# Row-tiled chunk decays and z projections, chunk steps regrouped one chunk ahead, and the weight set-up moved to GpSimd

## Chip, cores and metric

The kernel runs on all 8 NeuronCores of one Trainium2 chip. The batch of 64 images is split, 8 images a core, and the cores do not talk to each other. The metric is device time in microseconds (us) of the slowest core. All trace rows below are from core 4 of one profiled execution.

## What is computed

Three layers on x of shape (64, 64, 32, 32), each added to its input (cut from the reference):

```python
# 1: a diagonal LSTM over 63 anti-diagonals of the 32x32 image
gates = stos_w[:, :, 0] @ shifted(h) + stos_w[:, :, 1] @ h + stos_b + itos_w @ column + itos_b
i, g, f, o = split(gates, 4)
c_new = sigmoid(f) * c + sigmoid(i) * tanh(g)
h_new = c * sigmoid(o)                      # from the old c
# 2: two state-space blocks (forward, backward) on the 1024 tokens of each image
z, xbc, dt = split(x @ in_proj)             # then conv, silu, softplus(dt)
Lmat = exp(segsum(dt * A))
Y_diag = (C B^T * Lmat) @ (x * dt)
state  = decay * state + B^T (decayed x);   Y_off = C @ state * exp(cumsum)
y = rmsnorm((Y_diag + Y_off + x * D) * silu(z)) @ out_proj
# 3: mixture of 8 experts, top 2, on layer-normed tokens
```

## The kernel before

**Recurrence.** 63 steps (`DIAGS`). In each, TensorE adds for every gate a bias (bf16, `WB`), the input part (`XN`) and two state parts (`H`) with 64x64 tiles: 56 matmul records a step, all from L424, each with its weight load. ScalarE takes the sigmoid of the output gate (L785), of forget and input gates (L788), and the tanh (L789). VectorE computes h (L1056), forget times c (L1059), input times g in two halves (L1064) and the new c (L1067). GpSimd adds h to the image (L1336, `resid_done`). TensorE begins step n once c of step n-2 is there (`c_ready`) and its state part once h of step n-1 is. From step 36 on, VectorE does one operation of `setup_weights` (L1018 to L1042) behind each c.

**Pairs of images.** The rest works on 4 pairs of images in turn (`pairs`): `front` (projections), `chunks`, and `late` (normalisation, output projection, experts). The late work of a pair lies inside the front of the next one, placed by the table `SCHED`; only the last pair has its late work alone at the end. During `chunks` of a pair, the load, layer norm and transposes of the next pair are slipped in between quarters of the chunk steps (`begin(behind, quarter)`, `BEHIND`). The last pair has nothing to slip in.

**Front.** 40 fills, each a matmul group into one of 4 PSUM banks that ScalarE or VectorE then reads (`fill`, `fills`, `FB`). Fills 12 to 19 are z: `wz` times the tokens, L513, with the weights of one direction in rows 0 to 63 and of the other in rows 64 to 127 and zeros in the rest; ScalarE's Silu reads them (L836). Before fill 9 ScalarE writes `U` (L851), four copies of the row sums, each masked to the 32 rows of its stream.

**Chunks.** A pair makes 4 streams q (2 directions e by 2 images), 32 partition rows each, and 8 chunks k of 128 tokens. For one chunk TensorE does

- `decays` (L672, L674): for each q an outer sum into bank q, then a mask in two column halves; ScalarE takes its exponential into `LMS` (L962)
- `scores` (L685): C times B of each stream into bank 4, in two halves e; the second waits for the first (`g_half`) since both write that bank. VectorE multiplies `LMS` by them (L1290, `m_done`)
- `outputs` (L697 within the chunk, L702 from the state carried in), into banks 6 and 7
- `states` (L712), the chunk's own state

and VectorE then adds the skip (L1298, `y_skip`) and updates the state (L1307, `st_done`). `LMS` has two buffers. GpSimd prepares decayed x (L1384) and gates y (L1400). Everything waits on semaphores written by hand; the order on each engine is that of the code.

Of the kernel before, what the change touches and what calls it, by code (L numbers as in the profile page):

```python
# [8 lines left out]
ALU = mybir.AluOpType  # L9
# [107 lines left out]
def build(nc, d, out):  # L117
    with ExitStack() as ctx:
# [13 lines left out]
        cols, acol, ones_di = sb("cols", [P, C_END]), sb("acol", [P, 1]), sb("ones_di", [P, C])  # L132
        biasrow, ones_bf = sb("biasrow", [P, 2 * NE], BF16), sb("ones_bf", [P, Q], BF16)
# [18 lines left out]
        def carve(n):  # L152
# [36 lines left out]
        U = carve(NST * T // 2).bitcast(BF16).rearrange("p (q t) -> p q t", q=NST)  # L189
# [36 lines left out]
        rec_loaded, bias_loaded, w_loaded, setup_step, bias_step, acol_done = (  # L226
            sem(n) for n in ("rec_loaded", "bias_loaded", "w_loaded", "setup_step", "bias_step", "acol_done"))
# [28 lines left out]
        u_done = signal("u_done", NST)  # L256
# [9 lines left out]
        y_mm, st_mm, st_done = signal("y_mm", NST * NCH), signal("st_mm", 2 * NCH), signal("st_done", NST * NCH)  # L266
# [27 lines left out]
        SETUP = 16  # L294
# [36 lines left out]
        SETUP_FROM = 36  # L331
# [74 lines left out]
        def _(pe):  # L406
# [21 lines left out]
            for n in range(DIAGS):  # L428
# [4 lines left out]
                if n >= 2:  # L433
                    pe.wait_ge(c_ready, n - 1)
# [4 lines left out]
                for two in GATE_ORDER:  # L439
                    for g in two:  # L440
                        tiles(n, 0, g, XN[:, a:a + (WD - 1) * (inside - 1) + 1:WD - 1, :], G4 * inside, False, False)
# [10 lines left out]
            pe.wait_ge(setup_step, SETUP)  # L452
# [40 lines left out]
            def fill(t, j):  # L493
                what, b, u, e = fills[j]
                if j >= FB:
                    await_(pe, read_by[j - FB][0], t, read_by[j - FB][1])
# [15 lines left out]
                elif what == "z":  # L512
                    ins = mm(o, wz[:, e, :], xs[:, c0 + e:c0 + e + HALF], start=True, stop=True)  # L513
                elif what == "e":
                    await_(pe, u_done, t, 2 * e + b + 1)
                    ins = mm(o, sele[:, 2 * e + b, :], U[:, 2 * e + b, us], start=True, stop=True)
# [148 lines left out]
            def decays(t, k):  # L665
# [4 lines left out]
                for q in range(NST):  # L670
                    c = chunk(q, k)
                    mm(ps[:, q, :], U[:, q, Q * c:Q * c + Q], V[:, c, :, :], start=True, stop=False, skip_group_check=True)  # L672
# [16 lines left out]
            def outputs(t, k, e):  # L689

                c, bank = chunk(2 * e, k), 6 + e
                for q in (2 * e, 2 * e + 1):
                    ys = slice(Q * (q % 2), Q * (q % 2) + Q)
                    await_(pe, m_done, t, NST * k + q + 1)
                    for h in range(HEADS):
                        hs = slice(32 * h, 32 * h + 32)
                        ins = mm(ps[hs, bank, ys], XDT[:, q, c, hs], LMS[k % 2][:, q, h, :], start=True, stop=k == 0,  # L697
                                 skip_group_check=True, tile_position=(0, 32 * h))
                    if k:
                        for h in range(HEADS):  # L700
                            hs = slice(32 * h, 32 * h + 32)
                            ins = mm(ps[hs, bank, ys], ST[hs, q, :], ED[hs, q, Q * c:Q * c + Q], start=False,  # L702
                                     stop=True, skip_group_check=True, tile_position=(32 * h, 32 * h))
                    ins.then_inc(y_mm.sem, 1)

            def states(t, k, e):

                c, bank = chunk(2 * e, k), 6 + e
                for q in (2 * e, 2 * e + 1):
                    for h in range(HEADS):  # L710
                        hs, c0 = slice(32 * h, 32 * h + 32), 2 * Q + HD * (q % 2)
                        ins = mm(ps[hs, bank, c0:c0 + HD], BTOK[:, q % 2, c, e, :], XDEC[:, k % 2, q, hs],  # L712
                                 start=True, stop=True, skip_group_check=True, tile_position=(0, 32 * h))
# [7 lines left out]
            def chunks(t, before, behind):  # L721
# [4 lines left out]
                scores(t, 0, 0)  # L726
                decays(t, 0)
                scores(t, 0, 1)
                for k in range(NCH):
                    if k + 1 < NCH:  # L730
                        decays(t, k + 1)
                    if k:
                        await_(pe, y_skip, t, 2 * k)
                        await_(pe, st_done, t, NST * k)
                        if k == 1:
                            for way in ce_done:
                                await_(pe, way, t, 2)
                    elif before is not None:
                        await_(pe, outs_done, before, 2)
                    await_(pe, xdec_done, t, 2 * k + 2)  # L740
                    outputs(t, k, 0)
                    begin(behind, 4 * k)
                    states(t, k, 0)
                    begin(behind, 4 * k + 1)
                    outputs(t, k, 1)
                    if k + 1 < NCH:
                        scores(t, k + 1, 0)
                    begin(behind, 4 * k + 2)
                    states(t, k, 1)
                    if k + 1 < NCH:  # L750
                        scores(t, k + 1, 1)
# [8 lines left out]
        def _(act):  # L760
# [30 lines left out]
            act.wait_ge(setup_step, SETUP)  # L791
# [53 lines left out]
            def own_rows(t, before):  # L845
# [54 lines left out]
            def norm_square_late(t, ahead):  # L900
                if ahead is not None:
                    await_(act, u_done, ahead, NST)
# [51 lines left out]
            def chunks(t, before, behind):  # L954
                for k in range(NCH):
                    for q in range(NST):
                        await_(act, seg_mm, t, NST * k + q + 1)
                        if k >= 2:
                            await_(act, y_mm, t, NST * (k - 2) + q + 1)
                        elif k == 0 and before is not None:  # L960
                            await_(act, scaled, before, NUNIT)
                        do(LMS[k % 2][:, q, :, :], ps[:, q, :].rearrange("p (h t) -> p h t", h=HEADS), ACT.Exp, bias=0.0).then_inc(exp_done.sem, 1)  # L962
                        for f in SQUARES.get(4 * k + q, ()):
# [8 lines left out]
        def _(dve):  # L972
# [41 lines left out]
            def setup_weights():  # L1014
                dve.wait_ge(w_loaded, W_ALL)
                for e in range(2):
                    for j in range(2):
                        yield tt(wc[:, e, j, :], cw[:, e, j, :], wxbc[:, e, :], ALU.mult).then_inc(setup_step, 1)  # L1018
                for e in range(2):
                    yield ts(wout[:, e, :], wout[:, e, :], col(C_NW + e), None, ALU.mult).then_inc(setup_step, 1)  # L1020
                yield cp(ident_bf[:], ident[:]).then_inc(setup_step, 1)
                yield cp(sele[:], selef).then_inc(setup_step, 1)
                for e in range(2):
                    yield cp(mask[:, e, :, :], maskraw[:, e:e + 1, :].to_broadcast([P, HEADS, MB])).then_inc(setup_step, 1)

                yield nc.vector.memset(shares[:], 0.0).then_inc(setup_step, 1)
                yield nc.vector.memset(half[:], -0.5).then_inc(setup_step, 1)
                yield cp(share_of[:], share_of_f).then_inc(setup_step, 1)
                yield cp(bpart[:, 0, :], brow).then_inc(bias_step, 1)
                dve.wait_ge(bias_step, 1)  # L1030
                yield tt(brem, brow, bpart[:, 0, :], ALU.subtract).then_inc(bias_step, 1)
                dve.wait_ge(bias_step, 2)
                yield cp(bpart[:, 1, :], brem).then_inc(bias_step, 1)
                dve.wait_ge(bias_step, 3)
                yield tt(brow, brem, bpart[:, 1, :], ALU.subtract).then_inc(bias_step, 1)
                dve.wait_ge(bias_step, 4)
                yield cp(bpart[:, 2, :], brow).then_inc(bias_step, 1)
                dve.wait_ge(bias_step, 5)
                yield ts(biasrow[:], bpart[:, 0, B_RT:B_END], col(C_S), None, ALU.mult).then_inc(setup_step, 1)
                for m in (1, 2):  # L1040
                    dve.wait_ge(setup_step, SETUP - 3 + m)
                    yield stt(biasrow[:], bpart[:, m, B_RT:B_END], col(C_S + m), biasrow[:], ALU.mult, ALU.add).then_inc(setup_step, 1)  # L1042

            setup = setup_weights()
            for n in range(DIAGS):
# [22 lines left out]
                if n >= SETUP_FROM:  # L1068
                    next(setup, None)
# [457 lines left out]
```

## Time and profile before

| | |
|---|---|
| median of 3 runs | 718.0 us (717.88 to 719.28) |
| the profiled execution | 719.08 us, span of core 4 717.0 us |
| span of the 8 cores | 711.0 to 717.0 us |
| TensorE busy | 602.4 us, 84% |
| VectorE busy | 457.5 us, 64% |
| ScalarE busy | 335.9 us, 47% |
| GpSimd busy | 189.6 us, 26% |

The stages on core 4: loads and group norm to 38.3 us, the recurrence to 146.1, the first front to 211.8, then four times `chunks` (57 us, the last 55) with three fronts of some 73 us between, and the last late part from 656.5 to 717.0. A time in a row is from the start of the span. A busy TensorE is one with a matmul in flight by the profile's model, so it says nothing on how many tiles of the array work.

### The profile page before, as it was taken

Reading aid. Unit: us, or ns where it says so; the run is one execution under the profiler, and the core shown is the slowest. Engines: PE = TensorE matmul, PEld = TensorE weight load, DVE = VectorE, ACT = ScalarE, POOL = GpSimd, SP = SyncE. Lnnn points to the kernel's source line nnn. Section 1 sums busy time; section 2 is a strip of 40 time slices with the busy share of each in tenths; the row PEclk is TensorE's granted clock in tenths of the full one; section 3 lists DMA queues with packets and bytes.
Section 4 is the critical chain, followed back from the end, with each engine's and each line's share of the span. In section 5 each row is a group of like instructions: output and inputs, shape, how many; then the busy total and the mean of one; then the engine's idle time right before and its main releaser. Section 6 shows DMA issues by size and latency. Waiting matters only on the chain.

```text
span 716.9 us, 19755 instructions; the slowest of 8 cores (711.0 to 717.0 us)
## 1 busy us (share of the span) xinstructions
PE 602.4 (84%) x8516; PEld 329.9 (46%) x8516; DVE 457.5 (64%) x1019; ACT 335.9 (47%) x647; POOL 189.6 (26%) x255
## 2 busy tenths in 40 slices
PE   0089997738979999899999998999999899998257
PEld 0077776622455543464545344455534454553142
DVE  0758888535457665767676485776757587663544
ACT  0244444245753559660445877243578633334100
POOL 0101232100543430612533033243311523441100
PEclk9999999757999999979999998999999889999659
DMA  8100001110401000520110052010004111000021
GB/s 231 65 3 5 4 5 49 37 42 16 102 1 31 3 2 1 117 59 1 30 32 2 2 117 59 2 31 2 2 2 100 39 39 30 3 3 2 0 59 30
DMA packets 10023, 24.39 MB, mean 34 GB/s; under 512 B 2360, under 2 KB 5584, under 8 KB 8912
## 3 DMA queue, kind: packets, MB, share of 16 engines
q1 hardware_dynamic: 8400, 21.57, 12.4%
q10 hardware_dynamic: 1536, 1.55, 0.8%
q8 instruction: 67, 1.10, 0.7%
q14 instruction: 20, 0.16, 0.1%
HBM read 6.87 MB, written 3.67 MB: 15 GB/s over the span
## 4 chain that ended last, share of the span: by engine, by line
PE 63%; DVE 19%; ACT 9%; issue 5%; ACTq 2%; DMA 1%; DVEq 0%; POOLq 0%; POOL 0%
PE ps L511 6%; PE ps L697 6%; PE ps L702 5%; PE ps L672 5%; PE ps L685 5%; PE ps L424 5%; PE ps L612 4%; PE ps L513 4%; PE ps L674 4%; PE ps L531 4%; DVE sb_work L1064 3%; PE ps L596 3%; PE ps L506 3%; PE ps L712 2%; PE ps L457 2%
## 5 line engine op out<-in xcount | busy, mean ns | idle before, releaser
L962 ACT ACTIVATE sb_work<-ps 128x512 f32<-128x512 f32 x128 | 71.6, 596 | 85.2 <-PE ps L674 85.1
L424 PE MATMUL ps<-sb_work 64*64 64x4 f32 (+31 forms) x3024 | 87.3, 256 | 4.4 <-issue 4.4
L1290 DVE TENSOR_TENSOR sb_work<-sb_work,ps 128x512 f32<-128x512 f32 x128 | 79.9, 680 | 3.8 <-PE ps L685 3.8
L1400 POOL TENSOR_TENSOR sb_work<-sb_work 128x256 f32<-128x256 f32 x64 | 46.5, 726 | 130.7 <-DVE sb_work L1298 130.7
L424 PEld LDWEIGHTS ps<-sb_work 64*64 64x64 f32 x3024 | 75.2, 147 | 7.1 <-issue 4.8
L1298 DVE SCALAR_TENSOR_TENSOR sb_work<-sb_work,sb_cols,ps 128x256 f32<-128x256 f32 x64 | 30.7, 480 | 65.3 <-PE ps L712 65.3
L1349 POOL TENSOR_TENSOR sb_work<-sb_work,sb_hdelta 128x512 bf16<-128x512 f32 x32 | 37.3, 1200 | 112.0 <-DVE sb_work L1136 112.0
L1384 POOL TENSOR_TENSOR sb_work<-sb_work 128x256 f32<-128x256 f32 x64 | 45.4, 732 | 46.3 <-DVE sb_work L1169 46.3
L511 PE MATMUL ps<-sb_work,sb_wc 128*128 128x512 f32 x128 | 57.3, 597 | 0.0
L697 PE MATMUL ps<-sb_work 128*32 128x128 f32 x1024 | 52.6, 284 | 3.1 <-DVE sb_work L1290 3.1
L1239 DVE TENSOR_TENSOR sb_work<-sb_work,ps 128x512 f32<-128x512 f32 x64 | 41.1, 683 | 21.7 <-PE ps L596 21.7
L672 PE MATMUL ps<-sb_work 128*128 128x512 bf16 x128 | 49.8, 389 | 0.2
L1336 POOL TENSOR_TENSOR sb_work<-sb_work 128x4 f32<-128x4 f32 (+31 forms) x63 | 22.6, 358 | 101.9 <-DVE sb_work L1056 101.9
L702 PE MATMUL ps<-sb_work 32*32 32x128 f32 x896 | 47.8, 283 | 0.0
L685 PE MATMUL ps<-sb_work 32*128 32x128 f32 x256 | 45.2, 296 | 2.5 <-DVE sb_work L1169 2.5
L457 PE MATMUL ps<-sb_ident,sb_work 128*128 128x128 f32 x128 | 24.5, 339 | 22.6 <-DVE sb_work L1100 18.8
L836 ACT ACTIVATE sb_work<-ps,sb_cols 128x512 f32<-128x512 f32 x48 | 31.2, 683 | 16.8 <-PE ps L511 14.6
L513 PE MATMUL ps<-sb_work,sb_wz 128*128 128x512 f32 x64 | 34.2, 686 | 5.7 <-ACT sb_work L836 5.7
L685 PEld LDWEIGHTS ps<-sb_work 32*128 32x128 f32 x256 | 33.0, 185 | 12.6 <-issue 5.6
L674 PE MATMUL ps<-sb_mask,sb_ident_bf 128*64 128x256 bf16 x256 | 38.4, 297 | 0.0
L511 PEld LDWEIGHTS ps<-sb_work,sb_wc 128*128 128x128 f32 x128 | 23.4, 189 | 31.6 <-issue 30.9
L898 ACT ACTIVATE sb_work<-ps 128x512 f32<-128x512 f32 x8 | 4.8, 597 | 69.3 <-PE ps L612 69.3
(171 smaller groups left out, 1065.6 us busy)
## 6 DMA issues: line engine op xcount, KB each, us to landing
sb_work<-sb_work SPq DMA_DIRECT2D x48, 256.0 KB, 4.7
out<-sb_work SPq DMA_DIRECT2D x8, 256.0 KB, 3.2
sb_work<-t_scratch SPq DMA_DIRECT2D x3, 512.0 KB, 4.1
sb_work<-in_x SPq DMA_DIRECT2D x4, 256.0 KB, 7.7
sb_work<-in_x ACTq DMA_DIRECT2D x4, 256.0 KB, 6.5
t_scratch<-sb_work SPq DMA_DIRECT2D x1, 768.0 KB, 5.0
sb_reset<-in_reset SPq DMA_DIRECT2D x1, 512.0 KB, 7.7
sb_work<-in_share_of SPq DMA_DIRECT2D x1, 512.0 KB, 7.9
```

Of the source, the lines that this page charges most:

```text
L424: ins = mm(to, w, rhs[rows], start=start, stop=stop, skip_group_check=True, tile_position=(C * h, C * (h ^ GATE_AT[g][3])))
L511: ins = mm(o, wc[:, e, jj, 0:DI], xs[:, a:a + HALF], start=jj == 0, stop=jj == 1)
L513: ins = mm(o, wz[:, e, :], xs[:, c0 + e:c0 + e + HALF], start=True, stop=True)
L672: mm(ps[:, q, :], U[:, q, Q * c:Q * c + Q], V[:, c, :, :], start=True, stop=False, skip_group_check=True)
L674: ins = mm(ps[m:m + MB, q, :].rearrange("p (h t) -> p h t", h=HEADS)[:, :, m:m + MB], ident_bf[:, m:m + MB], mask[:, q // 2, :, :], start= ...
L685: ins = mm(ps[:, 4, Q * q:Q * q + Q], BCS[p0:p0 + 32, b, Q * c:Q * c + Q], C4[p0:p0 + 32, q, Q * c:Q * c + Q], start=True, stop=True, tile ...
L697: ins = mm(ps[hs, bank, ys], XDT[:, q, c, hs], LMS[k % 2][:, q, h, :], start=True, stop=k == 0, skip_group_check=True, tile_position=(0, 3 ...
L702: ins = mm(ps[hs, bank, ys], ST[hs, q, :], ED[hs, q, Q * c:Q * c + Q], start=False, stop=True, skip_group_check=True, tile_position=(32 * ...
L962: do(LMS[k % 2][:, q, :, :], ps[:, q, :].rearrange("p (h t) -> p h t", h=HEADS), ACT.Exp, bias=0.0).then_inc(exp_done.sem, 1)
L1290: tt(LM[:, q, :, :], LM[:, q, :, :], ps[:, 4, Q * q:Q * q + Q].unsqueeze(1).to_broadcast([P, HEADS, Q]), ALU.mult).then_inc(m_done.sem, 1)
L1384: tt(hv(XDEC[:, k % 2, 2 * e:2 * e + 2, :]), hv(XDT[:, 2 * e:2 * e + 2, c, :]), ZT[:, c, 2 * e:2 * e + 2, HEADS:2 * HEADS].unsqueeze(3).to ...
L1400: tt(SZ[:, qs, cs], SZ[:, qs, cs], XC[:, qs, cs], ALU.mult).then_inc(yg_done.sem, 1)
```

## The change

- `decays`: the four outer sums use only their stream's 32 rows (`tile_position` at row 0, 32, 64, 96) and stand together, each into its own bank; the masks follow together. `U` is then one array of all rows, written by one ScalarE operation with the summed columns `ucol`.
- z fills: each uses its 64 rows; the two directions stand one behind the other, and only the first waits, for both banks.
- chunk steps: `outputs` is split into `within` (all four q) and `carried` (all four q), `states` stands between them, `scores` runs two chunks and `decays` three chunks ahead; VectorE multiplies chunk k+1 before it does the skip and states of chunk k; ScalarE's slipped-in work moves by one chunk so that it keeps its place.
- recurrence: h lists the wait for c first; TensorE's first two gates of a step wait for `c_part` instead of `c_ready`, each half's input part directly behind its bias.
- set-up: 18 operations on GpSimd, one in every second step from step 4; 4 small ones (`row_step`) stay on VectorE, behind the last step, and TensorE, ScalarE and GpSimd wait for them.

```diff
+                    if n >= 2:
+                        pe.wait_ge(*((c_part, 3 * (n - 1)) if two == GATE_ORDER[0] else (c_ready, n - 1)))
...
-                if j >= FB:
-                    await_(pe, read_by[j - FB][0], t, read_by[j - FB][1])
+                if j >= FB and (what != "z" or e == 0):
+                    ahead = j - FB + (what == "z")
+                    await_(pe, read_by[ahead][0], t, read_by[ahead][1])
...
-                    ins = mm(o, wz[:, e, :], xs[:, c0 + e:c0 + e + HALF], start=True, stop=True)
+                    rows = slice(C * e, C * e + C)
+                    ins = mm(o, wz[rows, e, :], xs[rows, c0 + e:c0 + e + HALF], start=True, stop=True,
+                             skip_group_check=True, tile_position=(rows.start, 0))
...
-                    mm(ps[:, q, :], U[:, q, Q * c:Q * c + Q], V[:, c, :, :], start=True, stop=False, skip_group_check=True)
+                    mm(ps[:, q, :], U[rows, Q * c:Q * c + Q], V[rows, c, :, :], start=True, stop=False, skip_group_check=True,
+                       tile_position=(rows.start, 0))
+                for q in range(NST):
...
                 if e:
                     await_(pe, g_half, t, k + 1)
+                elif k:
+                    await_(pe, m_done, t, NST * k)
...
+                    for q in range(NST):
+                        within(t, k, q)
+                    await_(pe, xdec_done, t, 2 * k + 2)
+                    for e in range(2):
+                        states(k, e)
...
+                        for q in range(NST):
+                            carried(k, q)
...
+                    if k + 2 < NCH:
+                        for e in range(2):
+                            scores(t, k + 2, e)
                     begin(behind, 4 * k + 2)
...
+                    if k + 3 < NCH:
+                        decays(t, k + 3)
...
-                for q in range(NST):
-                    do(U[:, q, :], REM, ACT.Identity, scale=col(C_UA + q), bias=col(C_UB + q)).then_inc(u_done.sem, 1)
+                do(U, REM, ACT.Identity, scale=ucol[:, 0:1], bias=ucol[:, 1:2]).then_inc(u_done.sem, 1)
...
+                for q in range(NST):
+                    times_scores(0, q)
                 for k in range(NCH):
-                    await_(dve, g_mm, t, k + 1)
                     for q in range(NST):
+                        if k + 1 < NCH:
+                            times_scores(k + 1, q)
...
+                        if k:
+                            await_(dve, y_mm, t, 2 * (k - 1) + e + 1)
+                        else:
+                            await_(dve, st_mm, t, e + 1)
...
+                if n >= SETUP_FROM and n % 2 == 0:
+                    next(setup, None)
```

TensorE in the steady chunks. Before, one chunk step read as follows (`L697` and `L702` are `outputs`, `L712` `states`, `L685` `scores`, `L672` and `L674` `decays`):

```order
L672 MATMUL ps<-sb_work 128x512 [waits exp_done]
L674 MATMUL ps<-sb_mask,sb_ident_bf 64x4x64 x2
L697 MATMUL ps<-sb_work 32x128 [waits xdec_done,m_done,st_done,y_skip]
L697 MATMUL ps<-sb_work 32x128 x3
L702 MATMUL ps<-sb_work 32x128 x4
L697 MATMUL ps<-sb_work 32x128 [waits m_done]
L712 MATMUL ps<-sb_work 32x32 x8
L685 MATMUL ps<-sb_work 128x128 x2
L685 MATMUL ps<-sb_work 128x128 [waits g_half]
```

These are the kinds of row in their order; L672 with L674 stands four times, and L697 with L702 four times, with `scores` and `states` between the halves. Now the same engine has (`L706` `within`, `L726` `states`, `L715` `carried`, `L694` `scores`, `L677` and `L681` `decays`):

```order
L706 MATMUL ps<-sb_work 32x128 [waits m_done,st_done,y_skip]
L706 MATMUL ps<-sb_work 32x128 x3
L706 MATMUL ps<-sb_work 32x128 [waits m_done]
L726 MATMUL ps<-sb_work 32x32 [waits xdec_done]
L726 MATMUL ps<-sb_work 32x32 x15
L715 MATMUL ps<-sb_work 32x128 x16
L694 MATMUL ps<-sb_work 128x128 [waits m_done]
L694 MATMUL ps<-sb_work 128x128 [waits g_half]
L677 MATMUL ps<-sb_work 128x512 [waits exp_done]
L677 MATMUL ps<-sb_work 128x512 x3
L681 MATMUL ps<-sb_mask,sb_ident_bf 64x4x64 x8
```

What alternated now stands in blocks, and `scores` has a new wait, for VectorE's products of the chunk before it. VectorE at the start of `chunks`: before,

```order
L1290 TENSOR_TENSOR sb_work<-sb_work,ps 128x512 [waits exp_done,g_mm]
L1290 TENSOR_TENSOR sb_work<-sb_work,ps 128x512 [waits exp_done] x3
L1298 SCALAR_TENSOR_TENSOR sb_work<-sb_work,sb_cols,ps 128x2x128 [waits st_mm]
L1305 COPY sb_work<-ps 128x32 x2
```

and now (`L1284` the products, `L1302` the skip, `L1309` the first state)

```order
L1284 TENSOR_TENSOR sb_work<-sb_work,ps 128x512 [waits exp_done,g_mm]
L1284 TENSOR_TENSOR sb_work<-sb_work,ps 128x512 [waits exp_done] x3
L1302 SCALAR_TENSOR_TENSOR sb_work<-sb_work,sb_cols,ps 128x2x128 [waits st_mm]
L1309 COPY sb_work<-ps 128x32 x2
```

where the first two rows stand twice, so the products of chunk 1 come before the skip of chunk 0. TensorE in a step of the recurrence, before and then now:

```order
L424 MATMUL ps<-sb_ones_bf,sb_work 64x128 [waits c_ready]
L424 MATMUL ps<-sb_ones_bf,sb_work 64x128 x7
L424 MATMUL ps<-sb_work 64x28 x8
L424 MATMUL ps<-sb_work 64x128 [waits h_ready]
L424 MATMUL ps<-sb_work 64x128 x15
```

```order
L426 MATMUL ps<-sb_ones_bf,sb_work 64x128 [waits c_part]
L426 MATMUL ps<-sb_ones_bf,sb_work 64x128 x3
L426 MATMUL ps<-sb_work 64x28 x4
L426 MATMUL ps<-sb_ones_bf,sb_work 64x128 [waits c_ready]
L426 MATMUL ps<-sb_work 64x128 [waits h_ready]
L426 MATMUL ps<-sb_work 64x128 x15
```

Half of the bias and input part no longer waits for the new c.

## Rows read from the trace of the kernel before

In a row of Rows 1, after the stretch and its length, stand the busy us (and the number of instructions) of TensorE, its weight loads, VectorE, ScalarE and GpSimd, then the granted TensorE clock (1.00 is 2.4 GHz, 0.50 is 1.2 GHz), the DMA share and GB/s.

**Rows 1.** Busy time in stretches: recurrence, third and last `chunks`

```profile
38.30:146.10 107.80, 92.68 (x3528) 78.57 (x3528) 81.88 (x332) 44.52 (x188) 22.32 (x62) 0.95 0.06 17
...
471.40:528.50 57.10, 56.31 (x930) 29.38 (x932) 39.96 (x91) 27.65 (x49) 23.73 (x33) 1.00 0.05 11
601.60:656.50 54.90, 53.29 (x896) 27.40 (x896) 34.08 (x81) 21.09 (x36) 22.98 (x32) 0.97 0.05 12
```

**Rows 2.** The chain that ended last: start, duration, work; a steady chunk step

```profile
499.07 0.35 PE ps L702 x8
499.42 0.36 PE ps L697 x8
...
500.13 0.64 PE ps L685 x4
...
501.66 0.32 PE ps L672
501.98 0.23 PE ps L674 x2
...
508.36 0.32 PE ps L672
```

**Rows 3.** The same chain in chunk 0, which has no L702

```profile
477.89 0.12 PE ps L712 x16
478.01 0.44 PE ps L697 x16
```

**Rows 4.** Timeline of the last `chunks`, VectorE and ScalarE

```profile
637.53 2.25 ACT L962 ACTIVATE sb_work<-ps 128x512 f32<-128x512 f32 x4 [3.63 <-PE ps L674]
...
643.07 0.48 DVE L1298 SCALAR_TENSOR_TENSOR sb_work<-sb_work,sb_cols,ps 128x256 f32<-128x256 f32 x1 [1.38 <-PE ps L712]
643.47 0.40 DVE L1307 SCALAR_TENSOR_TENSOR sb_work<-sb_work,ps 128x32 f32<-128x32 f32 x2
...
643.78 2.48 DVE L1290 TENSOR_TENSOR sb_work<-sb_work,ps 128x512 f32<-128x512 f32 x4
```

**Rows 5.** Timeline, end of the last `chunks`; then its stretch 652:653, clock fourth

```profile
651.31 0.52 PE L697 MATMUL ps<-sb_work 128*32 128x128 f32 x8 [0.98 <-DVE sb_work L1290]
...
652.00:653.00 1.00, 1.00 (x20) 0.50 0.00 0
```

**Rows 6.** h in the recurrence, then the timeline of one step

```profile
L1056 DVE TENSOR_TENSOR sb_work<-sb_work,ps x63: 158/287/290, 40.4 to 145.9; 128x128 f32<-128x128 f32 x32, 128x124 f32<-128x124 f32 x1, 128x120 f32<-128x120 f32 x1, 128x116 f32<-128x116 f32 x1
...
82.57 0.29 DVE L1067 TENSOR_TENSOR sb_work<-ps,sb_work 128x128 f32<-128x128 f32 x1
...
82.92 0.31 PE L424 MATMUL ps<-sb_ones_bf,sb_work 64*64 64x128 bf16 x8 [0.15 <-DVE sb_work L1067]
...
83.06 0.29 DVE L1056 TENSOR_TENSOR sb_work<-sb_work,ps 128x128 f32<-128x128 f32 x1 [0.20 <-DVE sb_work L1067]
```

**Rows 7.** Two waits of the weight loads late in the recurrence

```profile
123.31 0.44 PEld L424 LDWEIGHTS ps<-sb_work 64*64 64x64 f32 x24 [1.12 <-issue]
...
127.03 0.21 PEld L424 LDWEIGHTS ps<-sb_work 64*64 64x64 f32 x8 [0.91 <-issue]
```

**Rows 8.** A c with a set-up operation and the h behind it, VectorE

```profile
104.65 0.27 DVE L1067 TENSOR_TENSOR sb_work<-ps,sb_work 128x108 f32<-128x108 f32 x1
104.84 0.35 DVE L1018 TENSOR_TENSOR sb_wc<-sb_work 128x192 f32<-128x192 f32 x1
105.13 0.27 DVE L1056 TENSOR_TENSOR sb_work<-sb_work,ps 128x104 f32<-128x104 f32 x1
```

**Rows 9.** GpSimd's copy of 1024 elements, whole run: count, busy us, mean ns

```profile
L1394 POOL COPY sb_work<-sb_work 128x1024 f32<-128x1024 f32 x4 | 4.1, 1032 | 0.0
```

**Rows 10.** Timeline of the second front: ScalarE's U, TensorE's z, ScalarE's Silu

```profile
293.14 4.62 ACT L851 ACTIVATE sb_work<-sb_work,sb_cols 128x1024 bf16<-128x1024 f32 x4
...
302.16 7.12 PE L513 MATMUL ps<-sb_work,sb_wz 128*128 128x512 f32 x12 [1.90 <-ACT sb_work L836]
...
306.55 0.60 ACT L836 ACTIVATE sb_work<-ps 128x512 f32<-128x512 f32 x1 [1.11 <-PE ps L513]
```

More of the change, by code:

```diff
@@ L687, in scores, with within, carried, states @@
                 ins.then_inc((g_mm if e else g_half).sem, 1)
[L689 to L703, printed above, removed]
+            def within(t, k, q):
+                c, bank, ys = chunk(q, k), 6 + q // 2, slice(Q * (q % 2), Q * (q % 2) + Q)
+                await_(pe, m_done, t, NST * k + q + 1)
+                for h in range(HEADS):
+                    hs = slice(32 * h, 32 * h + 32)
+                    ins = mm(ps[hs, bank, ys], XDT[:, q, c, hs], LMS[k % 2][:, q, h, :], start=q % 2 == 0, stop=k == 0,
+                             skip_group_check=True, tile_position=(0, 32 * h))
+                ins.then_inc(ya_mm.sem, 1)
+            def carried(k, q):
+                c, bank, ys = chunk(q, k), 6 + q // 2, slice(Q * (q % 2), Q * (q % 2) + Q)
+                for h in range(HEADS):
+                    hs = slice(32 * h, 32 * h + 32)
+                    ins = mm(ps[hs, bank, ys], ST[hs, q, :], ED[hs, q, Q * c:Q * c + Q], start=False,
+                             stop=True, skip_group_check=True, tile_position=(32 * h, 32 * h))
+                if q % 2:
                     ins.then_inc(y_mm.sem, 1)
-            def states(t, k, e):
+            def states(k, e):
                 c, bank = chunk(2 * e, k), 6 + e
@@ L725, in chunks @@
                 await_(pe, c4_done, t, C4_ALL)
[L726 removed]
                 decays(t, 0)
[L728 removed]
+                for e in range(2):
+                    scores(t, 0, e)
+                decays(t, 1)
+                for e in range(2):
+                    scores(t, 1, e)
+                decays(t, 2)
                 for k in range(NCH):
[L730 to L731 removed]
                     if k:
@@ L734, in chunks @@
                         await_(pe, st_done, t, NST * k)
+                    elif before is not None:
+                        await_(pe, outs_done, before, 2)
+                    for q in range(NST):
+                        within(t, k, q)
+                    await_(pe, xdec_done, t, 2 * k + 2)
+                    for e in range(2):
+                        states(k, e)
+                    begin(behind, 4 * k)
+                    if k:
                         if k == 1:
@@ L737, in chunks @@
                                 await_(pe, way, t, 2)
[L738 to L743, printed above, removed]
+                        for q in range(NST):
+                            carried(k, q)
                     begin(behind, 4 * k + 1)
-                    outputs(t, k, 1)
-                    if k + 1 < NCH:
-                        scores(t, k + 1, 0)
+                    if k + 2 < NCH:
+                        for e in range(2):
+                            scores(t, k + 2, e)
                     begin(behind, 4 * k + 2)
-                    states(t, k, 1)
-                    if k + 1 < NCH:
-                        scores(t, k + 1, 1)
+                    if k + 3 < NCH:
+                        decays(t, k + 3)
                     begin(behind, 4 * k + 3)
@@ L954, in chunks @@
             def chunks(t, before, behind):
-                for k in range(NCH):
+                for k in range(NCH + 1):
                     for q in range(NST):
[L957 to L963, printed above, removed]
+                        if k < NCH:
+                            await_(act, seg_mm, t, NST * k + q + 1)
+                            if k >= 2:
+                                await_(act, ya_mm, t, NST * (k - 2) + q + 1)
+                            elif k == 0 and before is not None:
+                                await_(act, scaled, before, NUNIT)
+                            do(LMS[k % 2][:, q, :, :], ps[:, q, :].rearrange("p (h t) -> p h t", h=HEADS), ACT.Exp, bias=0.0).then_inc(exp_done.sem, 1)
+                        quarter = 4 * (k - 1) + q
+                        for f in SQUARES.get(quarter, ()):
                             f(t)
                         if behind is not None:
-                            for f in BEHIND.get(4 * k + q, ()):
+                            for f in BEHIND.get(quarter, ()):
                                 f(behind, t)
```

116 lines of the change are left out of this document (58 added, 58 removed).

## The prediction

> **What bounds the kernel now.** I read the cores first, then busy time by stretch, then the chain of waits, then the timeline inside one chunk step, one recurrence step and one front. In the third `chunks` TensorE is busy 56.3 of 57.1 us, in the last 53.3 of 54.9; VectorE 40.0 and 34.1, ScalarE 27.7 and 21.1 [rows 1]. So this stage, 226 us of the 719, is TensorE's. The recurrence takes 107.8 us with TensorE at 92.7 and VectorE at 81.9: no engine is full, and h starts every (145.9 - 40.4) / 62 = 1.70 us [rows 1, 6], so it is a loop of waits. The fronts are mixed.
>
> The chain shows that what fills TensorE in a chunk is not all streaming. Its steady step lasts 508.36 - 501.66 = 6.70 us. L697 and L702, which alternate, take 0.36 and 0.35 each, but L697 twice in a row behind L712 takes 0.44 for two, 0.22 each [rows 2, 3]. The 0.14 between is paid where the tile shape changes. By the Trainium skill ("TensorEngine Tiling (Array Packing)", Key Properties) changing the tiling mode drains TensorE; the 0.14 agrees with that. `decays` is 4 times 0.32 and 0.23 = 2.20 [rows 2].
>
> **Chunk steps.** TensorE's new step, from those rows:
> - `within`: 0.36 + 3 x 0.22 = 1.02. `carried` the same 1.02, taking L702 to pack like L697 (equal alone). Before, the four pairs were 2.84.
> - `states`: no change of shape before them, 2 x 0.12 = 0.24 [rows 3].
> - `decays`: one outer sum takes 0.32, of which about 0.11 is the change of shape and 0.21 the 512 columns, so four on separate rows 0.32 if they overlap; a mask is 0.23, of which some 0.12 is the change of shape, so four take 0.12 + 4 x 0.11 = 0.56. With 0.32 that is 0.88 instead of 2.20. No row here has four row tiles alone side by side; L702 on the diagonal (eight records of 128 fp32 columns in 0.35) is the nearest and overlaps. If they don't overlap, four cost 0.32 + 3 x 0.21 = 0.95, step 1.51.
> - `scores`: 2 x 0.64 [rows 2] and now a bare wait of the second half for the first, which `states` used to cover. Unknown: 0 to 0.3; I take 0.12, so 1.40.
>
> Sum 4.56 against 6.70. VectorE per chunk: 2.48 for the products and 2 x (0.48 + 0.40), 4.24 [rows 4]. The pieces lie in two phases. While TensorE does `within`, `states`, `carried` (2.28), VectorE does the products of the next chunk (2.48); `scores` then waits for them. While TensorE does `scores` and `decays` (2.28), VectorE does skip and states (1.76), for which the next `within` waits. VectorE starts its products some 0.8 before TensorE's `within`, so a steady step is 4.6.
>
> A whole stage, for the last pair, by the same pieces from its first matmul: `decays` 0.9, `scores` to 2.3, products of chunk 0 to 4.9, `scores` of chunk 1 (they wait for the products) to 6.4, `decays` 7.3: the first `within`, where it used to start at 5.9. Chunk 0 has no `carried`: the second `within` at 11.1. Four full steps to 29.5; two without `decays`, set by VectorE, to 37.6; the last ends at 39.9 and the first gating behind it at 40.9. Before, that was 54.9: 14 us less. For the first three pairs VectorE also has 40.0 - 34.1 = 5.9 us of the next pair's norm [rows 1]. Its mean waits for ScalarE, which waits for a transpose; the square and the exponentials (2.25 for four [rows 4]) follow, and `decays` behind them wait: step 2 takes about 8, not 4.6 (VectorE's first two products 1.2, mean and centring 2.6, square 1.1, exponentials 2.3, `decays` 0.9), and steps 4 and 5 hold the other half of the norm, 3.3 together. Counted like the last stage that is 39.9 + 3.4 + 3.3, and 2 for the transposes and the projection of the next pair that close it: near 48.6 instead of 57.1, 8.5 less.
>
> **The clock takes some back.** In the last `chunks` TensorE waited 0.98 us at 650.3, and the granted clock stood at 0.50 soon after, with L697 at 0.52 instead of 0.43 and slower yet behind it [rows 5]. The new order has such waits: 0.7 and 1.2 in the prologue, some 2 in each of the last two steps, and those behind the norm. One fall costs what half the clock adds to about 3 us of matmuls, 1.5 at most. I take two a stage, less where VectorE hides them: 2.5 for each of the first three, 3 for the last. So 3 x 6 + 11 = 29 us.
>
> **Fronts.** At full clock two fp32 records of 128 columns a tile take 0.22 [rows 3], so one of 512 takes 0.44, and a z fill of two 0.88. A z pair now costs the same 0.88 if its halves overlap (6 fills took 7.12, more than 6 x 0.88, with a part at half clock [rows 10]). ScalarE's Silu of 0.60 had waited 1.11 for TensorE; eight of them at about 0.62 are 5.0 and become the bound. In the first front z ran at TensorE's pace, 8 x 0.88 = 7.0; with the first pair's 0.2 still to wait, 1.8 less. In the others ScalarE stands before z for the norm of the pair before, whose chain does not change, and TensorE waited 1.90 for it [rows 10]; only the last six fills gain: 1.2 each. U in one operation frees ScalarE for 3.4 of 4.6 us, but it then waits for the same norm: nothing. Fronts: 1.8 + 3 x 1.2 = 5.4. The Trainium skill says of this ("TensorEngine Tiling (Array Packing)", PSUM Bottleneck) that after tiling, the copy out of PSUM can become the limit; for z I count on that.
>
> **Recurrence.** h started 0.49 behind c, 0.20 of it after c had ended, though both are VectorE's own [rows 6]. Carried by h itself, this wait can cost between nothing and the same 0.20. The second loop (TensorE's end, sigmoid, forget, input, c, TensorE's bias) loses half the bias and input part, about 0.12 a step. The step goes by the slower of the two loops, so over the 40 steps with much work I count 0 to 0.15 each, 0 to 6 us, and for the last 15 nothing, because there TensorE stops for 0.91 and 1.12 us with no partner at 127.03 and 123.31, one stop each 3.7 us [rows 7]. Two loads in the row above and 112 records a step make that about every 256 records. In the full steps 256 records last 2.29 x 1.70 = 3.9 us, so these stops may be hidden just there and come out when the step shortens. The Trainium skill ("Runtime: NRT & Kernel Launch", Instruction fetch mechanics) says that instructions come in blocks of 256 and that crossing a boundary is mostly hidden; by that sentence the full 6 would come. By the rows I take 3.
>
> Set-up: an operation on VectorE began 0.19 after c, inside the gap before h, and h still came 0.48 behind c [rows 8]. So taking it away is worth 0. On GpSimd the largest is about 1.03 [rows 9] beside an idle 85 of 108 us [rows 1], and h only needs the residual of two steps before: 0. The four small operations left behind the last h cost about 0.2 each; the transposes and the table load wait for them: 0.6 more. Recurrence: 3 - 0.6 = 2.4.
>
> **Sum:** 29 + 5.4 + 2.4 = 36.8 of 719.1, the profiled execution. The median of the runs is 1.1 below that: 718.0 - 36.8 = 681.
>
> **Rivals.**
> - *All loops tighten and the clock holds.* For it: in the third `chunks` TensorE also waited, 57.1 - 56.3 = 0.8 us in all, and the clock stayed at 1.00 for the whole stretch [rows 1]. Chunks 39.5, fronts 6.5, recurrence 6: 666. With the chunk waits shorter still, 660. Chance 0.12.
> - *Row tiles do not run beside each other.* `decays` costs 1.51, the step 5.2 instead of 4.6: 0.6 for six steps in four stages, 14 us back, and z's 5.4 too: 700. The products L697 overlap only by columns, so no row excludes it. Chance 0.1.
> - *Slower: the clock.* If the steady step, now with a short wait in each phase, runs at 1.2 GHz, its 3.7 us of matmuls double and it lasts 8.3, 1.6 more than before: five such steps in four stages are +32, less the 7.8 of the other stages: 742. It decides when the step spends (6.7 - 4.56) / 3.7, six tenths, of its time there. Against: the recurrence at 86% busy had 0.95. Chance 0.05.
> - *No effect:* the order only moves the wait to VectorE, whose products cannot start before `scores`. Each step would be 2.48 + 1.40 + 2.28 + 0.5, 6.7 again: 716. Against: `scores` is ready two chunks ahead. Chance 0.02.
>
> **Numbers.** The forecast with its 0.71 spans 668 to 696: clock falls between one and four a stage, the recurrence 0 to 6, the wait in `scores` 0 to 0.3. The range 662 to 701 takes in most of the first two rivals. A measurement of this kernel cannot tell 0.2% from no change. Faster 0.93, same 0.02, slower 0.05.
>
> **What would show it.** Four outer sums in about 0.32 and the whole of `decays` near 0.9; steady steps of 4.6 with VectorE about full; z at ScalarE's pace; h 0.33 behind c; stops of TensorE without a partner as often per record as now, and longer in sum; clock at 0.50 in the prologue and the last steps of each `chunks`. I am wrong if the steady step is above 5.5, if half clock reaches the middle of a stage, or if the recurrence loses over 6 us or gains.

## The result: faster, 695.0 us, with two thirds of the forecast gain

The changed kernel takes 695.0 us (median of 4 runs, 691.66 to 695.15) against 718.64 us for the one before (4 runs). The ratio is 0.966, with a 95% interval of 0.9629 to 0.9692. The gain is 23.6 us, where 36.8 were forecast (719.1 to 682.3 by the profiled executions). The forecast of 681 was 14 us too low.

The metric is the slowest core, and the cores now differ more. These are the spans of the profiled execution, then TensorE's mean granted clock (1.00 is 2.4 GHz, 0.50 is 1.2 GHz); before, the cores lay between 711.0 and 717.0 us at a clock of 0.923 to 0.936.

```profile
core 0: 684.8 us, clock 0.884
core 1: 686.0 us, clock 0.879
core 2: 688.1 us, clock 0.887
core 3: 688.0 us, clock 0.877
core 4: 682.6 us, clock 0.864
core 5: 693.3 us, clock 0.852
core 6: 692.7 us, clock 0.863
core 7: 690.5 us, clock 0.868
```

In the other three runs the fastest core took 678.9, 677.5 and 678.9 us, and the slowest 689.9 (core 7), 693.1 (core 4) and 693.3 (core 3). Over the four runs times eight cores the median of the spans is 681.6 us; the median of the eight in the one profiled execution before was 714.6. So a typical core gained about 33 us, and the slowest one 24. The profiled execution is the one with the slowest cores of the four: the median of its eight is 688.1, that of the others 680.3 to 681.5. Its mean clocks are lower too, 0.852 to 0.887 against 0.869 to 0.896, so what its trace shows below is likely more loss by the clock than a typical core has. Which core is the slowest changes from run to run. All eight do the same work on other images.

### The profile page after: what moved, and what is told of

Read it like the earlier page. It is cut to its first block, busy times and chain, and to the rows that moved or that the text cites. A ratio compares the mean times of both kernels' runs of the same rounds, so it can differ in the third digit from the quotient of the medians.

```text
span 693.3 us, 19715 instructions; the slowest of 8 cores (682.6 to 693.3 us)
## 1 busy us (share of the span) xinstructions
PE 559.2 (81%) x8516; PEld 354.3 (51%) x8516; DVE 454.5 (66%) x1002; ACT 317.8 (46%) x635; POOL 196.4 (28%) x273
## 4 chain that ended last, share of the span: by engine, by line
PE 61%; DVE 21%; ACT 9%; issue 4%; POOL 2%; ACTq 1%; DMA 1%; POOLq 0%; DVEq 0%
PE ps L426 14%; PE ps L514 7%; PE ps L694 6%; PE ps L706 4%; DVE sb_work L1284 4%; PE ps L617 4%; PE ps L536 4%; PE ps L715 3%; PE ps L509 3%; PE ps L601 3%; PE ps L459 2%; PE ps L681 2%; DVE sb_work L1074 2%; DVE sb_work L1162 2%; DVE sb_work L1068 1%
## 5 line engine op out<-in xcount | busy, mean ns | idle before, releaser
L426 PE MATMUL ps<-sb_work 64*64 64x36 f32 (+31 forms) x3024 | 100.1, 282 | 3.7 <-issue 3.7
L982 ACT ACTIVATE sb_work<-ps 128x512 f32<-128x512 f32 x128 | 67.1, 600 | 73.7 <-PE ps L706 64.0
L1284 DVE TENSOR_TENSOR sb_work<-sb_work,ps 128x512 f32<-128x512 f32 x128 | 80.1, 681 | 19.3 <-PE ps L694 18.2
L426 PEld LDWEIGHTS ps<-sb_work 64*64 64x64 f32 x3024 | 88.5, 167 | 6.2 <-issue 4.4
L694 PE MATMUL ps<-sb_work 32*128 32x128 f32 x256 | 51.9, 328 | 17.0 <-DVE sb_work L1284 15.1
L1416 POOL TENSOR_TENSOR sb_work<-sb_work 128x256 f32<-128x256 f32 x64 | 45.5, 733 | 45.3 <-DVE sb_work L1162 45.3
L694 PEld LDWEIGHTS ps<-sb_work 32*128 32x128 f32 x256 | 38.2, 211 | 30.7 <-DVE sb_work L1284 18.7
L1302 DVE SCALAR_TENSOR_TENSOR sb_work<-sb_work,sb_cols,ps 128x256 f32<-128x256 f32 x64 | 30.5, 477 | 30.8 <-PE ps L715 26.5
L1365 POOL TENSOR_TENSOR sb_work<-sb_work 128x4 f32<-128x4 f32 (+31 forms) x63 | 22.5, 357 | 93.9 <-DVE sb_work L1047 93.9
L706 PE MATMUL ps<-sb_work 128*32 128x128 f32 x1024 | 43.5, 322 | 3.5 <-DVE sb_work L1302 3.2
L706 PEld LDWEIGHTS ps<-sb_work 128*32 128x32 f32 x1024 | 32.1, 128 | 12.3 <-issue 6.5
L426 PE MATMUL ps<-sb_ones_bf,sb_work 64*64 64x128 bf16 (+31 forms) x504 | 31.6, 234 | 7.3 <-ACT sb_work L798 6.3
L917 ACT ACTIVATE sb_work<-ps 128x512 f32<-128x512 f32 x8 | 4.8, 598 | 68.1 <-PE ps L617 68.1
L459 PEld LDWEIGHTS ps<-sb_ident,sb_work 128*128 128x128 f32 x128 | 19.4, 182 | 31.7 <-DVE sb_work L1093 23.6
L1395 POOL TENSOR_TENSOR sb_work<-sb_work 128x1024 f32<-128x1024 f32 x8 | 18.7, 2358 | 57.0 <-DVE sb_work L1158 57.0
```

The lines of the kernel that those rows point to most:

```text
L426: ins = mm(to, w, rhs[rows], start=start, stop=stop, skip_group_check=True, tile_position=(C * h, C * (h ^ GATE_AT[g][3])))
L459: t = nc.tensor.transpose(dst[:, Q * (k % KH):Q * (k % KH + 1)], src[:, Q * k:Q * k + Q], ident[:])
L694: ins = mm(ps[:, 4, Q * q:Q * q + Q], BCS[p0:p0 + 32, b, Q * c:Q * c + Q], C4[p0:p0 + 32, q, Q * c:Q * c + Q], start=True, stop=True, tile ...
L1284: tt(LM[:, q, :, :], LM[:, q, :, :], ps[:, 4, Q * q:Q * q + Q].unsqueeze(1).to_broadcast([P, HEADS, Q]), ALU.mult).then_inc(m_done.sem, 1)
L1416: tt(hv(XDEC[:, k % 2, 2 * e:2 * e + 2, :]), hv(XDT[:, 2 * e:2 * e + 2, c, :]), ZT[:, c, 2 * e:2 * e + 2, HEADS:2 * HEADS].unsqueeze(3).to ...
```

## The profile after

The rows are from core 5, the slowest, where nothing else is said. Busy times from the two pages of the profile, before to after: TensorE 602.4 to 559.2 us busy, VectorE 457.5 to 454.5, ScalarE 335.9 to 317.8, GpSimd 189.6 to 196.4. The granted clock over the span, in 40 equal slices and tenths of full speed, stands at 5 in three slices around the end of the recurrence and again near the end, and at 7 to 9 in most of the others:

```profile
PEclk9998888555877799998969999997899989899659
```

**The steady chunk step.** This is TensorE and VectorE in the last `chunks`, which has no next pair behind it: start, duration, engine, line. From one `decays` (608.03) to the next (612.52) the step is 4.49 us, where the old one was 6.70 [rows 2] and the forecast said 4.6.

```profile
608.03 0.09 PEld L677 LDWEIGHTS ps<-sb_work 32*128 32x128 bf16 x2
...
608.77 2.48 DVE L1284 TENSOR_TENSOR sb_work<-sb_work,ps 128x512 f32<-128x512 f32 x4 [0.30 <-PE ps L694]
...
608.88 0.63 PE L681 MATMUL ps<-sb_mask,sb_ident_bf 128*64 128x256 bf16 x8
609.43 1.08 PE L706 MATMUL ps<-sb_work 128*32 128x128 f32 x32
610.22 0.47 PEld L726 LDWEIGHTS ps<-sb_work 128*32 128x32 f32 x32
610.74 1.07 PE L715 MATMUL ps<-sb_work 32*32 32x128 f32 x32
611.45 0.48 DVE L1302 SCALAR_TENSOR_TENSOR sb_work<-sb_work,sb_cols,ps 128x256 f32<-128x256 f32 x1 [0.20 <-PE ps L715]
...
611.74 1.14 PE L694 MATMUL ps<-sb_work 32*128 32x128 f32 x5
612.52 0.39 PE L677 MATMUL ps<-sb_work 32*128 32x512 bf16 x2
```

Each piece is there. The within part (L706) takes 1.08 and the carried part (L715) 1.07, against 1.02 each; the products on VectorE start 0.66 ahead of L706, and of the whole step VectorE waits only 0.2 and 0.3.

**The row tiles.** The start of the second of the four `chunks` shows `decays` by itself, without other work between (the old pieces are in [rows 2]):

```profile
341.11 0.39 PE L677 MATMUL ps<-sb_work 32*128 32x512 bf16 x4 [0.26 <-DVE sb_work L1162]
341.43 0.63 PE L681 MATMUL ps<-sb_mask,sb_ident_bf 128*64 128x256 bf16 x8
341.99 1.47 PE L694 MATMUL ps<-sb_work 32*128 32x128 f32 x8
```

The masks start 0.32 behind the four outer sums, and the scores 0.88 behind them: four 32-row tiles take the time that one matmul of 128 rows took. `decays` went from 2.20 to 0.88.

**The first two steps of that stage, mostly at half clock.** Timeline of TensorE:

```profile
343.89 0.39 PE L677 MATMUL ps<-sb_work 32*128 32x512 bf16 x4 [0.43 <-ACT sb_work L982]
...
346.18 1.45 PE L694 MATMUL ps<-sb_work 32*128 32x128 f32 x5 [1.34 <-DVE sb_work L1284]
...
349.62 1.94 PE L706 MATMUL ps<-sb_work 128*32 128x128 f32 x32
...
355.38 0.61 PE L677 MATMUL ps<-sb_work 32*128 32x512 bf16 x4
...
356.92 1.94 PE L706 MATMUL ps<-sb_work 128*32 128x128 f32 x32
...
361.50 0.39 PE L677 MATMUL ps<-sb_work 32*128 32x512 bf16 x2
```

L706 takes 1.94 here and 1.08 in the steady step; the whole step, 355.38 to 361.50, takes 6.12 and not 4.49, though its last microsecond is no longer at half clock. The stretches of 3 us of the same stage show how long that lasts (after each stretch: its length, the busy us and number of instructions of TensorE, its weight loads, VectorE, ScalarE and GpSimd, then the granted clock, the DMA share and GB/s):

```profile
341.00:344.00 3.00, 2.40 (x24) 1.59 (x24) 3.00 (x4) 2.56 (x5) 2.87 (x2) 1.00 0.46 90
344.00:347.00 3.00, 1.66 (x16) 0.88 (x12) 2.13 (x4) 2.07 (x4) 2.34 (x4) 0.94 0.23 85
347.00:350.00 3.00, 2.95 (x24) 1.86 (x28) 1.69 (x3) 0.00 (x0) 0.00 (x0) 0.50 0.00 0
...
356.00:359.00 3.00, 3.00 (x68) 2.42 (x72) 0.92 (x2) 1.30 (x3) 0.00 (x0) 0.50 0.00 0
...
362.00:365.00 3.00, 3.00 (x88) 2.28 (x90) 2.07 (x3) 0.60 (x1) 1.49 (x3) 1.00 0.19 23
365.00:368.00 3.00, 0.86 (x32) 0.59 (x24) 2.93 (x5) 1.06 (x2) 0.00 (x0) 1.00 0.38 152
...
371.00:374.00 3.00, 3.00 (x80) 2.61 (x80) 1.15 (x2) 2.06 (x4) 0.15 (x1) 0.51 0.00 0
```

The length is not the same on every core. In their first stage core 0 stood at 0.50 for the whole of 211 to 226 us, and core 4, with the same instructions, only around 220 to 223 (0.98 in the 3 us before, 0.96 in the 3 us behind):

```profile
211.00:226.00 15.00, 13.73 (x136) 9.25 (x139) 8.71 (x18) 4.13 (x8) 4.79 (x8) 0.50 0.00 1
```

```profile
220.00:223.00 3.00, 3.00 (x73) 2.39 (x69) 2.23 (x5) 1.56 (x4) 0.00 (x0) 0.50 0.02 5
```

Ahead of the first fall TensorE was busy 2.40 and 1.66 of 3 us; then follow at least 12 us at 0.50 in which it is as good as always busy. Ahead of the second fall it was busy 0.86 of 3 us. The waits in it come with the norm of the next pair:

```profile
364.22 1.22 DVE L1068 TENSOR_REDUCE sb_work<-sb_work 128x16 f32<-128x1024 f32 x1 [0.70 <-ACT sb_work L825]
...
365.68 1.23 DVE L1074 TENSOR_TENSOR sb_work<-sb_work 128x1024 f32<-128x1024 f32 x1
366.82 1.28 DVE L1284 TENSOR_TENSOR sb_work<-sb_work,ps 128x512 f32<-128x512 f32 x2
...
366.94 1.06 ACT L814 ACTIVATE sb_work<-sb_work 128x1024 f32<-128x1024 f32 x1 [2.75 <-DVE sb_work L1074]
...
368.16 1.47 PE L694 MATMUL ps<-sb_work 32*128 32x128 f32 x8 [2.29 <-DVE sb_work L1284]
370.00 0.39 PE L677 MATMUL ps<-sb_work 32*128 32x512 bf16 x4 [0.37 <-ACT sb_work L982]
```

VectorE waits for ScalarE's residual (L825), takes mean and centring ahead of the last two products, and TensorE waits 2.29 us for these. This step goes from 361.50 to 370.00, 8.5 us; about 8 was forecast.

**Recurrence.** Two fences for core 5 and then two for core 0 of the same execution: h (count, duration in ns, first and last start in us), and the stretch 55 to 100 us in the columns above:

```profile
L1047 DVE TENSOR_TENSOR sb_work<-sb_work,ps x63: 159/287/291, 40.9 to 144.8; 128x128 f32<-128x128 f32 x32, 128x124 f32<-128x124 f32 x1, 128x120 f32<-128x120 f32 x1, 128x116 f32<-128x116 f32 x1
```

```profile
55.00:100.00 45.00, 45.00 (x1481) 40.38 (x1480) 37.76 (x133) 21.36 (x79) 16.13 (x39) 0.81 0.02 4
```

```profile
L1047 DVE TENSOR_TENSOR sb_work<-sb_work,ps x63: 160/287/291, 41.7 to 143.9; 128x128 f32<-128x128 f32 x32, 128x124 f32<-128x124 f32 x1, 128x120 f32<-128x120 f32 x1, 128x116 f32<-128x116 f32 x1
```

```profile
55.00:100.00 45.00, 44.88 (x1564) 36.69 (x1556) 39.75 (x140) 22.57 (x84) 16.89 (x41) 1.00 0.02 5
```

At 56 records a step, core 0 takes 45 x 56 / 1564 = 1.61 us a step, core 5 takes 45 x 56 / 1481 = 1.70. The starts of the 17th and the 33rd h say the same without counting records: they lie 27.5 us apart before (69.28 and 96.80), 26.0 on core 0 (69.03 and 95.05) and 27.4 on core 5 (69.13 and 96.54), that is 1.72, 1.63 and 1.71 a step. Both have TensorE busy for as good as the whole stretch. On core 0 and five others the granted clock is 1.00 there, on cores 4 and 5 it is 0.81, between the two levels.

**Fronts.** z of the second front: start, duration, engine and line:

```profile
303.60 2.10 PE L517 MATMUL ps<-sb_work,sb_wz 64*128 64x512 f32 x8 [3.13 <-ACT sb_work L856]
...
304.76 2.06 ACT L856 ACTIVATE sb_work<-ps 128x512 f32<-128x512 f32 x4 [0.24 <-PE ps L517]
...
307.06 0.60 ACT L856 ACTIVATE sb_work<-ps 128x512 f32<-128x512 f32 x1 [0.23 <-PE ps L517]
```

ScalarE now waits 0.24 for TensorE, where it waited 1.11 [rows 10]. The two are not at one clock: the 1.11 stood in a stretch at 0.54 (304 to 307 us of the kernel before), behind it at full clock the waits were 0.45 and 0.26; the new rows are at 1.00.

## The experiments: none was run

No kernel besides the two was run on the chip. What follows on causes is read from the two traces, and no cause is shown by an experiment. The traces have three comparisons that come near to one, since eight cores run the same instructions and the granted clock differs among them.

**First: one stage, eight cores.** For each core, the time from the first outer sum of a stage to the start of its last matmul within a chunk, and the mean granted clock of that stretch. The two rows are the second stage in time of core 4 and of core 5, with the same numbers of records:

```profile
334.90:383.90 49.00, 41.92 (x848) 31.61 (x852) 37.99 (x84) 25.64 (x48) 22.12 (x31) 0.86 0.09 24
```

```profile
341.10:393.00 51.90, 45.24 (x848) 34.18 (x852) 38.08 (x84) 25.01 (x46) 22.12 (x31) 0.80 0.08 23
```

All of them, in us at the clock:

| core | stage 1 | stage 2 | stage 3 | last stage |
|---|---|---|---|---|
| before, core 4 | 53.8 at 1.00 | 53.8 at 1.00 | 53.7 at 1.00 | 52.8 at 0.97 |
| after, 0 | 53.5 at 0.74 | 50.7 at 0.83 | 48.8 at 0.86 | 39.9 at 0.91 |
| 1 | 53.4 at 0.74 | 51.9 at 0.80 | 50.6 at 0.83 | 39.9 at 0.91 |
| 2 | 53.6 at 0.75 | 51.8 at 0.80 | 50.6 at 0.83 | 39.9 at 0.91 |
| 3 | 53.4 at 0.74 | 51.9 at 0.80 | 50.6 at 0.83 | 39.9 at 0.91 |
| 4 | 47.9 at 0.89 | 49.0 at 0.86 | 48.9 at 0.86 | 39.9 at 0.91 |
| 5 | 52.3 at 0.77 | 51.9 at 0.80 | 50.6 at 0.83 | 39.9 at 0.91 |
| 6 | 52.2 at 0.77 | 48.8 at 0.86 | 48.8 at 0.86 | 44.1 at 0.76 |
| 7 | 51.4 at 0.80 | 48.9 at 0.86 | 48.9 at 0.86 | 44.1 at 0.76 |

The first three stages fall near one line: 53.5 at 0.74, 51.9 at 0.80, 50.6 at 0.83, 48.9 at 0.86, 47.9 at 0.89, that is (53.5 - 47.9) / 0.15 = 37 us for the whole clock, 0.37 for each hundredth. The forecast of a stage with everything in it, 6.0 less than 53.8, is 47.8: it is what the one stage at 0.89 took. The mean of the 24 is 50.9. So the extra 3.1 us a stage over the best one go with the clock. On cores 0 to 3 the first stage took 53.4 to 53.6 at 0.74 to 0.75. Cores 1 and 2 had taken 53.8 and 53.7 there before, so on these two the clock took nearly the whole gain back; cores 0 and 3 had taken 55.9 and 56.4, both at 0.94.

**Second: one step, three clocks.** The within part L706, 32 records of one chunk, takes 1.08 at 1.00 and 1.94 at 0.50 (above). In the last stage of core 6 the clock came back from its first fall to 0.81 and stayed there, and L706 took 1.26:

```profile
606.51 1.26 PE L706 MATMUL ps<-sb_work 128*32 128x128 f32 x32
...
611.73 1.26 PE L706 MATMUL ps<-sb_work 128*32 128x128 f32 x32
```

The stretches of the same core, in the columns explained above:

```profile
596.00:602.00 6.00, 5.94 (x144) 4.74 (x144) 4.77 (x12) 2.16 (x5) 3.26 (x6) 0.81 0.01 3
602.00:614.00 12.00, 11.88 (x308) 9.59 (x300) 8.95 (x22) 5.70 (x11) 5.17 (x8) 0.81 0.03 5
```

The step is 611.73 - 606.51 = 5.22, against 4.49 at 1.00 and 6.12 mostly at 0.50, and the stage 44.1 against 39.9. That the matmul durations themselves stretch says that the clock makes the stage long, and not that a long stage lowers its mean.

**Third: with the norm and without.** The last stage has no next pair. At clocks of 0.89 and 0.91 core 4 took 47.9 with the norm and the transposes and 39.9 without: 8.0. The forecast had 3.4 and 3.3 for the norm inside this measure, 6.7. The two parts did not come as sized: on core 5 step 2 took 4.0 more than the steady step (8.5 for 4.49), and steps 4 and 5, at full clock with the other half of the norm, 5.17 and 5.24 (L706 at 376.85, 382.02 and 387.26 us), which is 1.4 together and not 3.3. The rest of the 8.0 is the transposes and the falls behind the norm, not parted here.

**Not run, and so left open.** Two kernels would have parted the causes. One fills TensorE's waits in the prologue and behind the norm with matmuls of constants whose output is not read:

```diff
                 decays(t, 0)
                 for e in range(2):
                     scores(t, 0, e)
+                keep_busy(2)
                 decays(t, 1)
+                keep_busy(6)
                 for e in range(2):
                     scores(t, 1, e)
```

If the clock answers to these waits, the three stages come near the best row of the table; if it falls however busy TensorE is, nothing moves. The other begins the norm behind the skip of step 2 and not ahead of two products, which takes away the 2.29 us wait itself:

```diff
-    c_mean=9, c_centre=9, ... c_square=11,
+    c_mean=11, c_centre=11, ... c_square=13,
```

Nor was the recurrence undone alone in the changed kernel, or the chunk steps alone. So the division of the gain below is by place in the trace, not by edit.

## Why the prediction was right in kind and off in size

The spans of before (core 4, 717.0) and after can be cut at the same instructions: the first and last h, the first outer sum and the last within matmul of each stage. The stages are in the table above; the others come from [rows 6], the h rows above, and the first outer sums, at 212.4 before, and at 214.0 (core 5) and 213.0 (core 4) after.

| part | forecast | core 5, the slowest | core 4 |
|---|---|---|---|
| up to the first h | 0 | +0.5 | +0.3 |
| recurrence, first to last h | -3.0 | -1.6 | -3.2 |
| end of it and first front | -1.2 | +2.7 | +3.5 |
| first three `chunks` | -18.0 | -6.5 | -15.5 |
| last `chunks` | -11.0 | -12.9 | -12.9 |
| three fronts between | -3.6 | -5.7 | -6.5 |
| last part | 0 | -0.2 | -0.1 |
| sum | -36.8 | -23.7 | -34.4 |

**Chunk steps: right in the steady step.** Its pieces came as reckoned: `decays` 0.88, the step 4.49 for 4.6, VectorE about full; and step 2 with the norm took 8.5 for 8. Off in size were the other half of the norm (1.4 for 3.3) and the prologue, below. That four row tiles run beside each other had been open, and they do; so the rival in which they do not is out. "No effect" is out too: the products do not wait for the step before them, they start 0.66 ahead of L706.

**The last stage: right, a little more than forecast.** The prologue was dearer: the first within matmul stood 600.53 - 591.61 = 8.9 behind the first outer sum, not 7.3, in part at 0.50. From there to the within part of the last chunk it took 630.73 - 600.53 = 30.2, where 37.6 - 7.3 = 30.3 had been reckoned at full clock. Of the 3 us set aside for the clock about half was not spent.

**The clock: this is the step that failed.** The prediction said "One fall costs what half the clock adds to about 3 us of matmuls, 1.5 at most", and took two a stage, 2.5 us. It named most of the places (the prologue, behind the norm, near the end), but not the length: the first fall of the stage shown lasts over 12 us, not 3, and took 6.12 - 4.49 = 1.6 us from the whole step in it and 0.86 from each group of L706. On the other cores the first fall lasted between some 3 us and more than 15. The size of the term can be estimated from the line of the table: at 1.00 a stage would take 47.9 - 11 x 0.37 = 43.8, so the clock cost 50.9 - 43.8 = 7.1 us in the mean stage and not 2.5. By the same estimate the pieces at full clock came 1.5 cheaper than the 53.8 - 8.5 = 45.3 forecast, which hid a part of the miss: that the best stage took just the 47.8 forecast is luck, two errors that cancel. On core 5 the first three stages came out at 52.3, 51.9 and 50.6 against 47.8 forecast, 11.4 us too long. The prediction's own sign of error, half clock that "reaches the middle of a stage", was met in part: the first fall reached step 1, and in the middle of the stage (371 to 374 of 341 to 393) stood the new fall behind step 2. Its single row for the cost of a fall [rows 5] was the end of a stage, where little work was left to be slow; it could show that the clock falls and not for how long.

**The first front: near on six cores, wrong on cores 4 and 5.** Forecast 1.8 less with 0.6 more for the small operations at the end of the recurrence; measured 2.7 more on core 5, and 3.5 on core 4. Core 0 needed 64.1 us from its last h to its first outer sum (143.9 to 208.0), core 5 needed 69.2 (144.8 to 214.0). Between 146 and 176 us their clocks were 0.64 and 0.57, and between 176 and 205 us:

```profile
176.00:205.00 29.00, 25.64 (x100) 13.84 (x99) 14.16 (x16) 18.88 (x33) 14.01 (x10) 0.94 0.34 73
```

```profile
176.00:205.00 29.00, 26.27 (x64) 9.95 (x61) 12.85 (x11) 16.46 (x26) 10.27 (x8) 0.80 0.33 72
```

The first is core 0, the second core 5: the same stretch at 0.94 and at 0.80, though not at quite the same place in the program. By its own times before (65.5 from last h to first outer sum) core 0 gained 1.4 us; the six cores other than 4 and 5 took 63.8 to 65.7, where the eight took 64.5 to 67.1 before, 1.4 less in the mean of these six. What z alone saved of it was not parted. That the low clock lies on the cores that had 0.81 through the recurrence, 4 and 5 alone, is what the trace shows; that the fuller recurrence brings it about is argued, not shown.

**Fronts between: more than forecast.** 1.9 each, not 1.2. A part of the surplus can be the clock, which stood at 0.54 in z of the second front before and at 1.00 after; that was not parted. z runs at ScalarE's pace, and by the Trainium skill ("TensorEngine Tiling (Array Packing)", PSUM Bottleneck) the copy out of PSUM can become the limit once tiling speeds up TensorE; ScalarE's wait of 0.24 agrees.

**Recurrence: near in sum on core 4, half of it on core 5, by another split.** The changed order gave the step 0.1 us on a core at 1.00 (1.63 for 1.72), within the 0 to 0.15 allowed, and nearly nothing at 0.81 (1.71). Whether the wait that h now carries or the earlier bias of TensorE gave it is not shown. h starts 0.33 behind c, as said:

```profile
82.51 0.29 DVE L1058 TENSOR_TENSOR sb_work<-ps,sb_work 128x128 f32<-128x128 f32 x1
...
82.84 0.29 DVE L1047 TENSOR_TENSOR sb_work<-sb_work,ps 128x128 f32<-128x128 f32 x1
```

But the prediction expected TensorE's stops without a partner to come out longer in sum. They did not: 6.3 us in 8 stops before, 4.3 in 7 on core 5 and 5.5 in 8 on core 0, the longest 1.5, 1.3 and 2.0. TensorE is now busy 44.88 of 45 us, so the next limit is likely there, but that is argued: a step made of nothing but matmul time would take 1.63 / 0.81 = 2.01 on core 5, and it took 1.71. So about a fifth of that loss shows. Nor does the clock tell cores 4 and 5 apart: both had 0.81 and 1.71, and what core 4 gained more lies behind the 33rd step and stays open. Its 3.2 for the 3.0 forecast is therefore in part luck.

```profile
PE ps L426 <- issue: 4.3, 7, 1.3
```

**Set-up on GpSimd: nothing, as forecast.** GpSimd goes on waiting for h (93.9 us in all before its residuals, by the page of the profile), and h waits for none of its operations in the steps read.

**The rivals.** "All loops tighten and the clock holds" (666) asked for the very thing that failed, a held clock. "Slower by the clock" (742) had the right mechanism and the wrong place: in the last stage of core 5 the steady steps keep 1.00, with TensorE busy 2.94 to 3.00 of each 3 us, and the falls stand behind the waits. Its point of decision was six tenths of the steady step at half clock. If the mean clock is made of the two levels 1.00 and 0.50, the stage at 0.80 stood at half clock for four tenths of its time and those at 0.74 for five; of the latter, core 1 gained 0.4 us and core 2, at 0.75, 0.1. So in the first stage of some cores this rival was close, and in the last stage far off. The truth lay between the forecast and this rival.

## What to carry to other kernels

A change that fills one engine's time makes its few remaining waits and its clock part of the cost: price a fall of the clock by its length, and look for a row that shows the length in a place where work follows, not at the end of a stage. When the metric is the slowest of eight cores, forecast the slowest, not the typical one; here the typical core gained about 33 us and the slowest 24. Where cores run the same instructions at different clocks, their stage times side by side give the price of the clock without a further run.

## What the runs showed that was not expected

- The granted clock stayed at 0.50 for over 12 us (347 to 359) with TensorE busy 2.94 to 3.00 of each 3 us, behind two stretches in which it was busy 2.40 and 1.66 of 3. Another core with the same instructions was back after some 3 us; what sets the length is open.
- The granted clock was 0.81 for tens of us on single cores: cores 4 and 5 from 55 to 100 us, cores 6 and 7 from 596 to 614 us, with the other cores at 1.00 in the recurrence. Before the change all eight stood at 1.00 from 55 to 100 us with TensorE busy 41.9 to 42.1 of 45; after it the busy time was 44.7 to 45.0 on all eight, and two had 0.81.
- Four 32-row tiles of 512 bf16 columns took 0.32 us together.
